# Four attention layers on one core: softmax sums of layer 3 taken from the exponentials instead of a column of ones, and another order of stages in layer 1

**Profile.** One profiled execution on the slowest core, in us unless ns is written; L12 is line 12 of the kernel. 1 busy time (PEld: TensorE's weight loads), 2 busy tenths in 40 slices (PEclk: granted clock), 3 DMA queues, 4 the chain that ended last, 5 costly groups with the idle time before them and its releaser, 6 DMA issues. The chain is left out here.

```text
span 2308.8 us, 47724 instructions
## 1 busy us (share of the span) xinstructions
PE 2166.1 (94%) x18208; PEld 1795.3 (78%) x18208; DVE 1478.3 (64%) x2839; ACT 1277.7 (55%) x3300; POOL 676.1 (29%) x650
## 2 busy tenths in 40 slices
PE   6999979998798999999999999999999899999889
PEld 4666646877587888888888888888887786776678
DVE  5788744554364766666566666666666539999963
ACT  4777754555543544444445444444444548888853
POOL 4443210111343412030302312030101506677740
PEclk9999989999899999999999999999999999999999
DMA  4000010000102001010100101000000201000000
GB/s 133 16 16 11 2 44 13 2 2 2 37 1 71 31 17 31 10 37 1 47 1 17 31 14 34 10 28 1 1 1 7 104 20 38 2 2 2 2 10 29
DMA packets 33662, 50.58 MB, mean 22 GB/s; under 512 B 2593, under 2 KB 22049, under 8 KB 32417
## 3 DMA queue, kind: packets, MB, share of 16 engines
q1 hardware_dynamic: 33440, 47.53, 6.8%
HBM read 45.43 MB, written 2.10 MB: 21 GB/s over the span
## 5 line engine op out<-in xcount | busy, mean ns | idle before, releaser
L690 ACT ACTIVATE l_probs<-l_s_psum,l_neg_max 128x129 f32<-128x129 f32 x512 | 181.7, 368 | 267.5 <-DVE l_neg_max L753 267.5
L777 DVE TENSOR_TENSOR x<-x,l_o_psum 128x512 f32<-128x512 f32 x256 | 176.2, 688 | 189.9 <-PE l_o_psum L644 187.9
L675 ACT ACTIVATE l_KT<-l_k_psum,cols 128x512 f32<-128x512 f32 x128 | 88.2, 689 | 198.0 <-PE l_k_psum L114 198.0
L522 POOL TENSOR_TENSOR l_head_w_high<-l_head_raw,one 128x768 fp32r<-128x768 f32 x30 | 44.5, 1484 | 516.9 <-PE l_o_psum L644 516.9
L1289 DVE TENSOR_REDUCE l_neg_max<-l_psum 128x2 f32<-128x512 f32 x256 | 164.5, 683 | 47.3 <-PE l_psum L1081 47.2
L2364 POOL TENSOR_TENSOR l_probs<-l_probs,l_mask_add 128x512 f32<-128x512 f32 x128 | 161.7, 1284 | 76.4 <-DVE l_probs L2592 76.4
L644 PE MATMUL l_o_psum<-l_head_w_high,l_context_low 128*128 128x256 f32 x512 | 155.5, 304 | 8.8 <-DVE l_context_low L758 8.8
L758 DVE SCALAR_TENSOR_TENSOR l_context_low<-l_c_psum,cols,l_context_high 128x512 fp32r<-128x512 f32 x128 | 95.8, 748 | 105.4 <-ACT l_context_high L682 104.7
L1220 ACT ACTIVATE l_PT<-l_psum 128x512 f32<-128x512 f32 x256 | 132.2, 602 | 55.2 <-PE l_psum L1109 52.5
L2534 ACT ACTIVATE l_probs<-l_probs,l_neg_max 128x128 f32<-128x128 f32 x512 | 159.8, 396 | 5.1 <-DVE l_neg_max L2599 4.7
L644 PE MATMUL l_o_psum<-l_head_w_high,l_context_high 128*128 128x256 f32 x512 | 144.4, 282 | 5.1 <-DVE x L777 3.1
(11 more groups left out here) (303 smaller groups left out, 6422.4 us busy)
## 6 DMA issues: line engine op xcount, KB each, us to landing
l_head_raw<-in_l_heads SPq DMA_DIRECT2D x32, 384.0 KB, 3.0
l_w<-in_l_w SPq DMA_DIRECT2D x4, 1024.0 KB, 10.0
l_ctx_in<-in_ctx_T SPq DMA_DIRECT2D x16, 256.0 KB, 5.6
l_value_raw<-in_l_values SPq DMA_DIRECT2D x8, 512.0 KB, 3.7
l_value_rows<-in_l_rows SPq DMA_DIRECT2D x8, 512.0 KB, 5.2
l_x_in<-in_x_T SPq DMA_DIRECT2D x16, 128.0 KB, 2.2
l_x_in<-in_ctx_T SPq DMA_DIRECT2D x16, 128.0 KB, 2.5
values<-in_l_w SPq DMA_DIRECT2D x2, 1024.0 KB, 5.9
```

Of the source, the lines that this page charges most:

```text
L690: last = act.activation(probs[:, i, :], scores[:, i // 2, i % 2, :], ACT.Exp, bias=neg_max[:, i:i + 1], scale=1.0, accum_out=den[:, i:i + 1])
L777: dve.tensor_tensor(out=x, in0=x, in1=o_bank[:, :], op=ALU.add).then_inc(o_free, 1)
```

**Starting point.**

| | us |
|---|---|
| median of 3 runs (2311.04 to 2315.41) | 2311.36 |
| profiled execution, its own time | 2311.04 |
| span of its profile | 2308.8 |
| TensorE busy (matmul) | 2166.1 (94%) |
| VectorE busy | 1478.3 (64%) |
| ScalarE busy | 1277.7 (55%) |
| GpSimd busy | 676.1 (29%) |

**Task.**

```python
# layer 1: queries from latents, keys and values from [ctx; latents] (256 keys per batch)
attn = einsum('bkhd,bnhd->bhkn', q, kmat) / DH
attn = where(full_mask, attn, -inf)
out = einsum('bhkn,bnhd->bkhd', softmax(attn), v).reshape(b, k_len, H) @ out_w + out_b + residual
out = rmsnorm(out, postnorm_w)
out = gelu(out @ mlp_w1 + mlp_b1) @ mlp_w2 + mlp_b2 + residual
...
# layer 3: self-attention, then cross-attention, then an MLP (128 keys per batch)
def attention(q, k, v, mask):
    scores = einsum('bhqd,bhkd->bhqk', q, k) / sqrt(HD)
    scores = scores * mask - 10000.0 * (1.0 - mask)
    return einsum('bhqk,bhkd->bhqd', softmax(scores), v)
x = hidden_states + merge_heads(attention(q, k, v, ltor_mask)) @ w_ao + b_ao
x = x + merge_heads(attention(q2, k2, v2, cross_mask)) @ w_co + b_co
return x + gelu(layernorm(x) @ w1 + b1) @ w2 + b2
```

**Modification.** It has two parts. In attention 3 the activation that takes the exponentials of a head also sums them (accum_out) into a tile den of two slots; the 16 reciprocals are taken from den, as a stage of their own on VectorE with a place in the table, and the multiplication reads them. The ones in V are no longer written, and column 16 of the slots is no longer read. ScalarE waits for the reciprocals of unit u-2 before it starts the exponentials of unit u. In attention 1 only the places in AT1 differ.

```diff
--- before.py
+++ after.py
@@ -1352,36 +1352,36 @@
 
 
 AT1 = {
-    "x_T": (-6.21,),
-    "x_T_a": (-6.67,),
-    "query": (-5.83,),
-    "query_a": (-6.17,),
-    "round_q": (-2.38,),
-    "key": (-5.53, -5.15),
-    "key_a": (-5.75, -5.49),
-    "round_k": (-1.83,),
-    "value": (-3.88,),
-    "values": (-6.46,),
-    "rows": (-4.97, -4.95, -4.34, -4.25, -4, -4, -4, -4),
-    "maximum": (-7.77, -7.66, -6.92, -6.86, -6.8, -6.8, -6.8, -6.8),
-    "parts": (-6.68,),
-    "neg_T": (-3.88,),
-    "neg_T_a": (-4.18,),
-    "score": (-3.64, -2.99),
-    "exponents": (-4.15, -4.11, -3.97, -3.97, -3.18, -3.18, -3.18, -3.18),
-    "context": (-2.79,),
-    "slots": (-3.17,),
-    "untangle": (-2.57,),
-    "share": (-5.18,),
-    "context_T": (-2.03,),
-    "turned_T": (-2.38,),
-    "out": (-1.12,),
-    "residual": (1.1,),
-    "added": (-3.85,),
-    "square": (-3.38,),
-    "root": (2.52,),
-    "scaled": (1.63,),
-    "normed": (2.28,),
+    "x_T": (-4.74,),
+    "x_T_a": (-5.23,),
+    "query": (-3.58,),
+    "query_a": (-4.1,),
+    "round_q": (-3.28,),
+    "key": (-3.54, -3.4),
+    "key_a": (-4.06, -4.04),
+    "round_k": (-3.14,),
+    "value": (-2.32,),
+    "values": (-2.38,),
+    "rows": (-3.3, -2.91, -2.87, -2.6, -2.47, -2.4, -2.33, -2.33),
+    "maximum": (-3.85, -3.18, -3.05, -2.88, -2.88, -2.88, -2.88, -2.88),
+    "parts": (-2.87,),
+    "neg_T": (-2.02,),
+    "neg_T_a": (-2.51,),
+    "score": (-1.98, -1.37),
+    "exponents": (-2.48, -2.36, -2.35, -2.27, -2.03, -1.51, -1.51, -1.51),
+    "context": (-0.91,),
+    "slots": (-1.29,),
+    "untangle": (-0.55,),
+    "share": (-0.92,),
+    "context_T": (-0.36,),
+    "turned_T": (-0.61,),
+    "out": (-0,),
+    "residual": (-0.01,),
+    "added": (-0.36,),
+    "square": (-0.26,),
+    "root": (1,),
+    "scaled": (0.92,),
+    "normed": (2.15,),
     "normed_a": (1.84,),
 }
 GROUP_STAGES1 = ("x_T", "x_T_a", "query", "query_a", "key", "key_a", "round_q", "round_k", "root", "scaled", "normed",
@@ -2176,6 +2176,7 @@
     "context": (2.11,),
     "slots": (2.2,),
     "untangle": (2.46,),
+    "reciprocal": (1.74,),
     "share": (2.37,),
     "context_T": (3.05,),
     "turned_T": (3.08,),
@@ -2213,7 +2214,7 @@
 
     for u in range(UNITS3):
         for stage in ("product", "mask", "maximum", "exponents", "turn", "turned", "score", "value", "values", "context",
-                      "slots", "untangle", "share", "context_T", "turned_T", "out", "added"):
+                      "slots", "untangle", "reciprocal", "share", "context_T", "turned_T", "out", "added"):
             add(stage, u, u)
         if u == 0 or u >= B:
             add("mask_of", u, u)
@@ -2266,7 +2267,8 @@
         V = sb("V", [P, 2, H, SLOT])
         probs = sb("probs", [P, SCORES3, 4, S])
         neg_max = sb("neg_max", [P, SCORES3, 4])
-        rden = sb("rden", [P, H, 1])
+        den = sb("den", [P, 2, H])
+        rden = sb("rden", [P, 2, H])
         PT = sb("PT", [P, 2, 4, BANK])
         slots = sb("slots", [P, BANK])
         ctx_q = sb("ctx_q", [P, D])
@@ -2450,8 +2452,6 @@
                 last.then_inc(full, 1)
 
             def context(u):
-                if u == 0:
-                    pe.wait_ge(V_cleared, 2)
                 emptied(pe, "value", u)
                 for r in range(4):
                     emptied(pe, "turn", u, r)
@@ -2529,9 +2529,12 @@
             def exponents(u, r):
                 s = 4 * u + r
                 act.wait_ge(max_done, s + 1)
+                if u >= 2 and r == 0:
+                    act.wait_ge(rden_done, u - 1)
                 for m in range(4):
                     p = probs[:, s % SCORES3, m, :]
-                    last = act.activation(p, p, ACT.Exp, bias=neg_max[:, s % SCORES3, m:m + 1], scale=1.0)
+                    last = act.activation(p, p, ACT.Exp, bias=neg_max[:, s % SCORES3, m:m + 1], scale=1.0,
+                                          accum_out=den[:, u % 2, 4 * r + m:4 * r + m + 1])
                 last.then_inc(exp_done, 1)
 
             def turned(u, r):
@@ -2563,7 +2566,6 @@
         def _(dve):
             dve.memset(V[:, :, :, :], 0.0).then_inc(V_cleared, 1)
             dve.wait_ge(V_cleared, 1)
-            dve.memset(V[:, :, :, 16:17], 1.0).then_inc(V_cleared, 1)
 
             def stats_of(n, i):
                 if n >= 4:
@@ -2616,17 +2618,20 @@
                 dve.tensor_tensor(out=V[:, u % 2, :, 0:16], in0=bank[:, 0:D].rearrange("p (h d) -> p h d", h=H),
                                   in1=bias.rearrange("p (h d) -> p h d", h=H), op=ALU.add).then_inc(free, 1)
 
+            def reciprocal(u):
+                dve.wait_ge(exp_done, 4 * u + 4)
+                dve.reciprocal(rden[:, u % 2, :], den[:, u % 2, :]).then_inc(rden_done, 1)
+
             def share(u):
                 bank, full, free, k = work("untangle", u)
                 dve.wait_ge(full, k + 1)
-                slot = bank[:, :].rearrange("p (x t d) -> p x t d", x=8, t=2)
-                by_head = rden[:, :, :].rearrange("p (x t) n -> p x t n", x=8)
-                dve.reciprocal(by_head, slot[:, :, :, 16:17]).then_inc(rden_done, 1)
+                dve.wait_ge(rden_done, u + 1)
                 if u:
                     filled(dve, "context_T", u - 1)
-                dve.wait_ge(rden_done, u + 1)
-                dve.tensor_tensor(out=ctx_q[:, :].rearrange("p (t x d) -> p x t d", t=2, x=8), in0=slot[:, :, :, 0:16],
-                                  in1=by_head.to_broadcast([P, 8, 2, 16]), op=ALU.mult).then_inc(free, 1)
+                dve.tensor_tensor(out=ctx_q[:, :].rearrange("p (t x d) -> p x t d", t=2, x=8),
+                                  in0=bank[:, :].rearrange("p (x t d) -> p x t d", x=8, t=2)[:, :, :, 0:16],
+                                  in1=rden[:, u % 2, :].rearrange("p (x t) -> p x t", x=8).unsqueeze(3)
+                                  .to_broadcast([P, 8, 2, 16]), op=ALU.mult).then_inc(free, 1)
 
             def added(u):
                 bank, full, free, k = work("out", u)
@@ -2636,7 +2641,7 @@
                 dve.tensor_tensor(out=x, in0=x, in1=bank[:, 0:D], op=ALU.add).then_inc(free, 1)
 
             order.run({"stats": stats_of, "scaled": scaled, "product": product_of, "maximum": maximum, "turned": turned,
-                       "values": values, "share": share, "added": added})
+                       "values": values, "reciprocal": reciprocal, "share": share, "added": added})
 
 
 def build(nc, dram, out):
```

**Outcome.** The edit cost 1.2% of the run time.

The changed kernel takes 2337.99 us (median of 4 runs, 2332.64 to 2347.64) where the kernel before takes 2311.2 (2309.35 to 2315.41): ratio 1.0118, 95% interval 1.0077 to 1.016. It is 27 us slower.

A forecast was written before the change was run, and what follows sets the result against it. It took layer 3's attention as bound by nearly full VectorE, TensorE and ScalarE, and layer 1 by TensorE. 2311.4 + 12 (layer 3) - 1 (layer 1) = 2322 us, range 2305 to 2342.

The forecast's parts named there:

- Layer 3's attention would be stretched by 12 us: Layer 3's attention: accumulator reads behind the exponentials stretch the stage 15 to 20 us, less 5 of relief: plus 12.
- ScalarE gets 29 to 42 us more to do: Layer 3's exponentials: 512 accumulator reads, 0.23 us times 128 groups is 29 us, up to 42 as they read SBUF.
- the assumption that an in-order engine needs a good part of its idle time: Layer 3: ScalarE, busy about 295 of 303 us with waits for TensorE still to come, must partly stretch the stage.
- VectorE would be relieved by 0.15 to 0.3 us a unit: Layer 3: memset gone, reciprocal reads SBUF and no longer sits before the multiplication; 5 to 10 us over 32 units.
- In layer 1 the order can move only a few us: Layer 1's attention: TensorE busy 209.9 of 231 us, so a new order gives or costs a few us at most.
- minus 1 us forecast: Layer 1's attention: the effect taken for the changed order alone, minus 1 us.
- a term that was too large by 10 us: Layer 3's attention: the plus 12 us for accumulator reads on ScalarE, relief already subtracted.

**Why the direction was right and most of the reasons were not.**

The main cause of the 27 us is layer 1's new table, not the accumulator reads. The table alone cost 21.6 us (2333.95 against 2312.37 us), the new softmax sums of layer 3 alone 2.4 us (2314.74). With the new table TensorE is busy 20.7 us longer on the same matmuls, because small products that ran side by side no longer stand next to each other, and beneath that lie waits that the new order sets (points 3 and 4).

1. *Layer 3's attention would be stretched by 12 us because ScalarE gets 29 to 42 us more to do.* The direction held, the size didn't. ScalarE got 38 us more to do between the first and the last exponentials (251.5 to 289.6 us busy), as forecast. But its idle time there fell from 36.5 to 1.9 us and took almost all of it; the stage grew by 3.5 us, and the kernel by 2.4 (with the sums taken but the reciprocals left as before, by 6.2). The step that failed is the assumption that an in-order engine needs a good part of its idle time. Most of it was spent in short waits for products of TensorE. With ScalarE running later the waits nearly vanished (those for TensorE from 29.9 us to 1.8).

2. *VectorE would be relieved by 0.15 to 0.3 us a unit, 5 to 10 us in all, since its reciprocal reads SBUF and no longer sits right before the multiplication.* The size held, by the second reason alone. The reciprocal of 128x16 takes 240 ns from SBUF where it took 249 from PSUM, 0.3 us over 32 units. But the multiplication had started 0.35 us behind the reciprocal's start, since it waited for it; now VectorE's next instruction starts 0.16 us behind, 0.19 us less a unit and 6 us over 32. How much of that reached the kernel's time is not settled: with the sums taken but not used it took 6.2 us more than before, with the whole change of layer 3 2.4, and the two intervals overlap.

3. *In layer 1 the order can move only a few us, since TensorE is busy 210 of 231 us.* This is the step that failed with the largest error, minus 1 us forecast against plus 21.6 measured. It read busy time as work that the order can't change. TensorE's busy time between the first and the last unit rose from 193.8 to 214.5 us with the same matmuls. The products for the row maxima use only 32 of its 128 rows each, and neighbours in different groups of rows run at once: two next to each other took 0.64 us, one alone 0.63. The old table has them in 46 runs, the new one in 95. That running side by side is worth much was shown directly. With the old order untouched and all these products in one group of rows, TensorE was busy 28.9 us longer in the same stretch with the same idle time, and the kernel took 2344.0 instead of 2312.4 us.

4. *What the lost neighbours alone explain.* Not all. Placed together again in the new table they freed 15.2 us of TensorE, and the kernel took 2336.0 us, no less than the 2334.0 without: TensorE's idle time rose by 21.9 us, now mostly in waits for PSUM banks that VectorE empties late in its new order; putting the products together had also changed which product gets which bank. With three places moved (the eviction of the values and the fourth maximum earlier on VectorE, the last three exponentials earlier on ScalarE), the kernel took 2321.7 us with the products spread and 2303.7 with them together. So the products' places are worth 18 us once the waits are gone and nothing before; the waits are worth 12 us with the products spread, and 32 with them together (which of the three places gives how much was not tried). The loss is both causes one under the other, and no split of the 21.6 us between them is the right one.

5. *The rest of it.* Of the table's 21.6 us, 18.1 arise between the first and the last unit. Filling the pipeline, from the first transpose to the first multiplication by the reciprocals, takes 38.7 us where it took 35.1, and the drain 0.5 us more. TensorE's clock isn't the reason for these few us. From 375 to 400 us it was 0.86 of full speed on average before and with the table alone; in the profiled execution of the whole change it was 0.66, and the fill took 42.9 us. The windows in this order:

```profile
375.00:400.00 25.00, 22.61 (x246) 18.29 (x246) 13.04 (x24) 10.01 (x18) 3.83 (x4) 0.86 0.00 1
375.00:400.00 25.00, 22.40 (x178) 17.44 (x176) 11.47 (x21) 10.66 (x19) 4.48 (x5) 0.86 0.00 1
375.00:400.00 25.00, 24.54 (x168) 19.10 (x165) 10.99 (x19) 9.32 (x17) 2.77 (x3) 0.66 0.00 1
```

Layer 1's program is the same in the last two, so the 4.2 us between their fills are not the table's; they go with a longer stay at the lower of the clock's two levels (0.50, 1.2 GHz: 380 to 390 us in the last, 380 to 385 in the others). From 365 to 380 us, before and as it fell, TensorE was busy 10.5, 11.1 and 11.5 us of 15 in the three.

The forecast of 2322 us was nearer to the measured 2338 than its reasons deserved, and that was luck: a term that was too large by 10 us stood in for one that was missing with 23.

**What to carry to other kernels.**

Before calling a stage bound by TensorE's busy time, look whether it has products that use only some of its rows; for these the place beside one another is part of the cost, and a reordering that spreads them adds busy time without adding an instruction (here 20.7 us). When undoing a suspected cause gives nothing back though its busy time goes down, look for the waits that took its place and remove both, since a loss can have two layers that hide each other. Idle time of an in-order engine that consists of many short waits for a neighbour can take in new work almost fully: here 38 us of added work for 3.5 us of stage, or for 6 where nothing else was relieved.

**What the runs showed of the hardware.**

- Two row products in different groups of 32 rows took 0.64 us together, one alone 0.63. Where four of them stood next to half a unit's score products, these overlapped too, and moving all row products to one group cost 31.6 us over 128 of them. The Trainium skill ("TensorE: Matmul & The Clock Gate", Part 3, "The mechanism") puts the span of several such matmuls at that of one plus about 4 ns for each further one; the 0.64 against 0.63 us agrees.
- Reading the accumulator after a 128x128 exponential moved the start of the next one from 0.294 to 0.385 us behind its own, though the read is listed with 0.19 to 0.59 us: only the starts tell what it costs.
- A reciprocal of 128x16 took 240 ns from SBUF and 248 from PSUM, and the multiplication behind it, which reads PSUM in both kernels, 411 and 425 ns (medians after and before).
- An instruction of VectorE that needs the result of the one before it started 0.35 us behind that one's start, one that does not need it 0.16 us behind (the reciprocal of 128x16, listed with 0.25 and 0.24 us).
